# Causal attention with two heads over the 128 rows of TensorE, and the mask laid into each bank first

### What does this kernel compute?

```python
x = x + L0_attn(layernorm(x));  x = x + L0_ffn(layernorm(x))
x = x + L1_attn(layernorm(x));  x = x + L1_ffn(layernorm(x))

def L0_attn(X):                       # X: 4 x 512 x 256
    Xn = (X - mu) * rsqrt(var + EPS) * ln_g + ln_b
    Q, K, V = (split_heads(Xn @ W + b) for W, b in ((Wq, bq), (Wk, bk), (Wv, bv)))   # 16 heads of 16
    scores = einsum('bhqd,bhkd->bhqk', Q, K) / sqrt(16)
    A = softmax(where(causal, scores, -inf))
    return einsum('bhqk,bhkd->bhqd', A, V) @ Wo + bo
```

### What does the change do?

The first layer's attention becomes a function of its own. The lowest product (low times low) goes; the three that remain and the two rows of maxima make 50 rows, and two heads stand at rows 0 and 64 of one stack. The scores of two heads go to two banks, one after the other. The mask is no longer a 128-column matmul on the diagonal behind the scores, but one of the bank's whole width in front of them. PSUM gives three banks to first scores and to both transposes, which had a bank of their own. The projection stores each part as often as it is used (three for q, three for k), with features ordered so that the heads of a block lie next to each other; the weights' columns are put in that order on the host. DVE's loop is unrolled.

```diff
+Q_PARTS, K_PARTS = (0, 0, 1), (0, 1, 0)
+WIDE = (3, 2, 1, 0)
+NARROW = ()
+def causal_attention(nc, tag, ident, ident_bf, mask_q, mask_wide, q_dram, k_dram, v_dram, att_dram, heads, pitch,
+                     scale):
...
+    of_parts = len(Q_PARTS) * hd
+    neg_row = of_parts
+    depth = neg_row + 2
...
+        ps_1 = s.psum("ps_1", [P, 3, S])
...
+                for dram, stack in ((q_dram, qs), (k_dram, ks)):
+                    for m in range(2):
+                        head = g * hu % of_block + m
+                        src = dram[g * hu // of_block].rearrange("a (d x) t -> (a d) x t", x=of_block)
+                        sp.dma_start(stack[z][m * half:m * half + of_parts, :, :].bitcast(F32),
+                                     src[:, head:head + 3:2, bass.ds(b * S, S)]).then_inc(qk_loaded[z], 16)
...
+                for m in range(2):
+                    for r in range(2):
+                        row, first = m * half + neg_row + r, (2 * m + r) * 2 * CT
+                        sp.dma_start(qs[u.slot][row:row + 1, :, :].bitcast(F32),
+                                     neg_t[first:first + 2 * CT, :]).then_inc(neg_loaded[u.slot], 16)
...
+                each = (r,) if i >= 2 else (0, 1)
+                outs = [ps_1[:, bank_of(place + m), 0:len(each) * w] for m in range(2)]
+                if i in WIDE:
+                    for m in range(2):
+                        pe.matmul(outs[m], ident_bf[:, :], masks(i), start=True, stop=False)
+                for a, r in enumerate(each):
+                    for m in range(2):
+                        at = slice(m * half, m * half + of_parts)
+                        ins = pe.matmul(outs[m][:, a * w:(a + 1) * w], qs[z][at, r, i * P:(i + 1) * P],
+                                        ks[z][at, r, 0:w], start=i not in WIDE,
+                                        stop=i not in NARROW and (i not in WIDE or a == len(each) - 1))
...
+                for m in range(2):
+                    at = slice(m * half, m * half + depth)
+                    ins = pe.matmul(ps_2[:, n % 2, m, 0:S - off(j)], ks[z][at, r, j * P:(j + 1) * P],
+                                    qs[z][at, r, off(j):S], start=True, stop=True)
...
+                scores_q(u, 3, 0, 0, maxima(8))
+                scores_k(v, 0, 0)
+                values(t, 2)
+                scores_q(u, 3, 1, 2, maxima_and_output(9))
+                scores_k(v, 0, 1)
+                scores_q(w, 2, 0, 4, maxima(11))
+                scores_k(v, 1, 0)
+                values(t, 3)
+                scores_q(w, 2, 1, 6, maxima(13))
+                scores_k(v, 1, 1)
+                turn_maxima(u, maxima(14))
+                scores_q(w, 1, 0, 10, maxima_and_copy(16))
+                scores_k(v, 2, 0)
+                values(v, 0)
+                scores_k(v, 2, 1)
+                scores_q(w, 0, 0, 12, maxima(17))
+                scores_k(v, 3, 0)
+                turn_output(t, before_output)
+                values(v, 1)
+                scores_k(v, 3, 1)
...
+                for m in range(2):
+                    bank = ps_1[:, bank_of(place + m), 0:len(each) * w]
+                    if i in WIDE or i in NARROW:
+                        out = mx[:, m, each[0]:each[-1] + 1, i]
+                        ins = dve.tensor_reduce(out, bank.rearrange("p (h w) -> p h w", w=w), AX_X, ALU.max)
...
+                for m in range(2):
+                    dve.tensor_scalar(neg[:, m, 0, :, :], mx[:, m, :, :], -1.0, None, ALU.mult)
...
+                    for place, part in enumerate(stacked[j] if stacked else ()):
+                        sp.dma_start(dst[:, place].rearrange("k p t -> p k t")[:, :, bass.ds(c * CHUNK, CHUNK)],
+                                     (hi, lo)[part][:, j, :, :].bitcast(F32)).then_inc(qk_stored, 16)
...
-                wait(act, qk_stored, c * 64)
+                wait(act, qk_stored, c * 16 * n_stores)
```

More of the change, by code:

```diff
@@ L45, in sem, with make_constants @@
         return self.ctx.enter_context(self.nc.semaphore(f"{self.tag}_{name}"))
[L51 removed]
+def make_constants(nc, x_dram, x_sb, ident, ident_bf, mask_q, mask_wide):
     with ExitStack() as ctx:
@@ L66, in _ @@
         def _(pool):
-            for t in (ident, ident_bf, mask_q):
+            for t in (ident, ident_bf):
                 pool.memset(t[:, :], 0.0).then_inc(filled, 1)
-            pool.wait_ge(filled, 3)
+            pool.memset(mask_q[:, :, :], 0.0).then_inc(filled, 1)
+            pool.memset(mask_wide[:, :], 0.0).then_inc(filled, 1)
+            pool.wait_ge(filled, 4)
             for t in (ident, ident_bf):
@@ L72, in _ @@
                                    pattern=[[-1, P]], channel_multiplier=1).then_inc(shaped, 1)
-            pool.affine_select(out=mask_q[:, :], in_=mask_q[:, :], compare_op=ALU.is_ge, fill=NEG, base=0,
+            for n, width in enumerate((P, 2 * P, 4 * P)):
+                for a in range(0, S, width):
+                    diagonal = mask_q[:, n, a + width - P:a + width]
+                    pool.affine_select(out=diagonal, in_=diagonal, compare_op=ALU.is_ge, fill=NEG, base=0,
+                                       pattern=[[-1, P]], channel_multiplier=1).then_inc(shaped, 1)
+            diagonal = mask_wide[:, S - P:S]
+            pool.affine_select(out=diagonal, in_=diagonal, compare_op=ALU.is_ge, fill=NEG, base=0,
                                pattern=[[-1, P]], channel_multiplier=1).then_inc(shaped, 1)
-            pool.wait_ge(shaped, 3)
+            pool.wait_ge(shaped, 2 + 4 + 2 + 1 + 1)
 def wait(eng, sem, n):
@@ L146, in token_tile, with project_qkv @@
     return x[:, bass.ds(n, 1), :].rearrange("p o d -> p (o d)")
-def project_qkv(nc, tag, x_sb, ident, w, affine, q_dram, k_dram, v_dram, heads, pitch):
+def project_qkv(nc, tag, x_sb, ident, w, affine, q_dram, k_dram, v_dram, heads, pitch, stacked=None):
     hd = D // heads
@@ L194, in project_qkv @@
         NQ = 2 * KD
+        n_stores = sum(len(parts) for parts in stacked) if stacked else 4
         @block.sync
@@ L210, in body @@
                     sp.wait_ge(lo_done, c * NQ + (j + 1) * KD)
-                    for part, t in enumerate((hi, lo)):
+                    for place, part in enumerate(stacked[j] if stacked else ()):
+                        sp.dma_start(dst[:, place].rearrange("k p t -> p k t")[:, :, bass.ds(c * CHUNK, CHUNK)],
+                                     (hi, lo)[part][:, j, :, :].bitcast(F32)).then_inc(qk_stored, 16)
+                    for part, t in enumerate(() if stacked else (hi, lo)):
                         sp.dma_start(dst[part].rearrange("(k p) t -> p k t", p=P)[:, :, bass.ds(c * CHUNK, CHUNK)],
@@ L218, in _ @@
             chunks(sp, body)
-            sp.wait_ge(qk_stored, 16 * 4 * NCH)
+            sp.wait_ge(qk_stored, 16 * n_stores * NCH)
             sp.wait_ge(v_stored, 16 * NCH)
@@ L257, in body @@
                     norm(c + 1)
-                wait(dve, qk_stored, c * 64)
+                wait(dve, qk_stored, c * 16 * n_stores)
                 for n in range(NQ):
@@ L736, in _, with loop, off, width @@
             loop(dve, body)
-PARTS_16 = [(((0, 0), (16, 1), (32, 0), (48, 1)), ((0, 0), (16, 0), (32, 1), (48, 1)))]
+Q_PARTS, K_PARTS = (0, 0, 1), (0, 1, 0)
[3 more added lines that the diff above has]
+                     scale):
+    hu = heads * UF // D
+    hd = D // heads
+    nt = CT * hu
+    nx = nt // 2
+    rows = hu * pitch
+    half = P // 2
+    of_block = heads // KD
+    of_parts = len(Q_PARTS) * hd
+    neg_row = of_parts
+    depth = neg_row + 2
+    with ExitStack() as ctx:
+        s = Scope(nc, ctx, tag)
+        qs = [s.sbuf(f"qs{z}", [P, 2, S], F32R) for z in range(SLOTS)]
+        ks = [s.sbuf(f"ks{z}", [P, 2, S], F32R) for z in range(SLOTS)]
+        vs = [s.sbuf(f"vs{z}", [P, CT, rows]) for z in range(SLOTS)]
+        pt = s.sbuf("pt", [P, nt, S])
+        masked_scores = s.sbuf("masked_scores", [P, 2, S])
+        mx = s.sbuf("mx", [P, 2, 2, CT])
+        neg = s.sbuf("neg", [P, 2, 2, 2, CT], F32R)
+        neg_t = s.sbuf("neg_t", [2 * nt, P])
+        osb = s.sbuf("osb", [rows, S])
+        rsum = s.sbuf("rsum", [P, CT, hu, 1])
+        att = s.sbuf("att", [P, CT, UF])
+        ps_1 = s.psum("ps_1", [P, 3, S])
+        ps_2 = s.psum("ps_2", [P, 2, 2, S])
+        ps_o = s.psum("ps_o", [rows, S])
+        ones_set = [s.sem(f"ones_set{z}") for z in range(SLOTS)]
+        qk_loaded = [s.sem(f"qk_loaded{z}") for z in range(SLOTS)]
+        v_loaded = [s.sem(f"v_loaded{z}") for z in range(SLOTS)]
+        neg_loaded = [s.sem(f"neg_loaded{z}") for z in range(SLOTS)]
+        s1_done = s.sem("s1_done")
+        max_done = s.sem("max_done")
+        neg_ready = s.sem("neg_ready")
+        neg_turned = s.sem("neg_turned")
+        neg_copied = s.sem("neg_copied")
+        s2_done = s.sem("s2_done")
+        exp_done = s.sem("exp_done")
+        exp_seen = s.sem("exp_seen")
+        masked = s.sem("masked")
+        pv_done = s.sem("pv_done")
```

(281 more changed lines are left out.)

5 lines of the change are left out of this document (2 added, 3 removed).

### What does the profiler show before the change?

The page is one execution under the profiler, slowest core; times in us unless marked ns, Lnnn a source line. Parts: engine busy times, 40 slices in busy tenths (PEclk is TensorE's granted clock), DMA queues, the critical chain, the costliest instruction groups (busy, mean ns, idle before and its releaser), DMA issues. The chain is left out here.

```text
span 1639.2 us, 23544 instructions
## 1 busy us (share of the span) xinstructions
PE 1298.8 (79%) x6028; PEld 910.2 (56%) x6028; DVE 783.0 (48%) x2451; ACT 378.5 (23%) x746; POOL 382.5 (23%) x478
## 2 busy tenths in 40 slices
PE   3859999648899999796997637136799999999960
PEld 2435555436688887553554624123576777777740
DVE  6746666268422312253442564011455665565646
ACT  1205555333121201132332111000122222222210
POOL 0042222423100000001001106735133333333320
PEclk9959999869999999898998758557799999999985
DMA  3698795411970000056452002212899999999959
GB/s 107 225 174 117 119 125 86 104 49 66 324 224 1 0 0 0 26 217 173 127 137 77 29 1 78 110 58 82 236 306 292 306 316 305 302 318 306 314 182 327
DMA packets 189717, 260.04 MB, mean 159 GB/s; under 512 B 43887, under 2 KB 119375, under 8 KB 189655
## 3 DMA queue, kind: packets, MB, share of 16 engines
q1 hardware_dynamic: 141847, 190.33, 43.1%
q10 hardware_dynamic: 35568, 34.74, 7.0%
q0 software_dynamic: 12240, 34.23, 5.8%
HBM read 173.11 MB, written 85.78 MB: 158 GB/s over the span
## 5 line engine op out<-in xcount | busy, mean ns | idle before, releaser
L1553 PE MATMUL experts_ps_gu<-experts_wgu,experts_xt 128*128 128x352 f32 x636 | 218.4, 466 | 4.7 <-DMA experts_wgu<-L_ffn_w_gate_up 3.5
L1689 POOL DMA_INDIRECT y_parts<-experts_y,experts_at x159 | 152.5, 959 | 284.1 <-DVE experts_y L1645 281.0
L701 DVE TENSOR_REDUCE att_mx<-att_ps 128x1 f32<-128x512 f32 (+3 forms) x240 | 151.6, 654 | 135.1 <-PE att_ps L568 66.7
L564 PE MATMUL att_ps<-att_ks,att_qs 96*128 96x512 f32 (+4 forms) x384 | 156.7, 474 | 31.1 <-DMA att_ks<-k_parts 28.2
L1574 PE MATMUL experts_ps_y<-experts_wd,experts_ht 96*128 96x256 f32 x636 | 164.2, 381 | 0.0
L661 ACT ACTIVATE att_pt<-att_ps 128x1024 f32<-128x1024 f32 (+3 forms) x160 | 121.8, 765 | 135.4 <-PE att_ps L586 135.4
L1553 PEld LDWEIGHTS experts_ps_gu<-experts_wgu,experts_xt 128*128 128x128 f32 x636 | 121.2, 192 | 49.8 <-DMA experts_wgu<-L_ffn_w_gate_up 3.9
L1596 ACT ACTIVATE experts_xt<-experts_ps_x 128x256 f32<-128x256 f32 x159 | 60.9, 383 | 346.0 <-PE experts_ps_x L1542 227.9
L564 PEld LDWEIGHTS att_ps<-att_ks,att_qs 96*128 96x128 f32 (+1 forms) x384 | 78.2, 206 | 94.8 <-issue 61.6
L1383 POOL DMA_INDIRECT x_sorted<-all_rows,moe_slots x96 | 94.9, 988 | 112.6 <-DVE moe_slots L1376 84.2
L586 PE MATMUL att_ps<-att_qs,att_ks 128*128 128x512 f32 (+3 forms) x384 | 108.6, 379 | 10.1 <-DMA att_qs<-att_neg_t 9.0
(11 more groups left out here) (202 smaller groups left out, 2081.9 us busy)
## 6 DMA issues: line engine op xcount, KB each, us to landing
experts_wgu<-L_ffn_w_gate_up SPq DMA_DIRECT2D x159, 352.0 KB
experts_wd<-L_ffn_w_down SPq DMA_DIRECT2D x159, 176.0 KB
experts_x<-x_sorted ACTq DMA_DIRECT2D x159, 136.0 KB
x_sorted<-mlp_w_empty SPq DMA_DIRECT2D x26, 816.0 KB, 10.6
att_qs<-q_parts SPq DMA_DIRECT2D x112, 128.0 KB, 3.5
att_ks<-k_parts SPq DMA_DIRECT2D x112, 128.0 KB, 5.3
combine_got<-y_parts ACTq DMA_DIRECT2D x24, 512.0 KB, 9.5
q_parts<-qkv_hi SPq DMA_DIRECT2D x8, 512.0 KB, 2.9
```

Source lines behind the costliest of these rows:

```text
L564: ins = pe.matmul(out, qs[a][z][0:rows_a, h, i * P:(i + 1) * P], ks[a][z][0:rows_a, h, 0:width(i)], start=a == 0, stop=a == last_part and ...
L701: dve.tensor_reduce(mx[:, hs[0]:hs[-1] + 1, i], ps_1[:, (u.c * ng + g) % 2, 0:len(hs) * width(i)] .rearrange("p (h w) -> p h w", h=len(hs) ...
L1553: ins = pe.matmul(ps_gu[:, u.bank, 0:2 * FE], xt[:, u.bank, k, :], wgu[u.slot][:, k, :], start=k == 0, stop=k == KD - 1)
L1689: pool.indirect_dma_start(out=parts_dram[:, :], out_offset=bass.IndirectOffsetOnAxis(ap=at[u.slot][:, 0:1], axis=0), in_=y[u.slot][:, :], ...
```

### How long did it take before?

| | us |
|---|---|
| median of 3 runs (lowest to highest) | 1646.02 (1645.59 to 1658.35) |
| profiled execution, its own time | 1640.9 |
| span of the profile | 1639.2 |
| busy PE / DVE / ACT / POOL over the span | 1298.8 / 783.0 / 378.5 / 382.5 |
| attention of the first layer, first score matmul | from 99.5 |

### What happened to the run time?

Slower: a run takes 3.9% more time than it did.

The changed kernel takes 1713.25 us (median of 10 runs, 1700.3 to 1727.01) against 1646.9 us before (also 10 runs): ratio 1.0386 (95% interval 1.0348 to 1.0424), 66 us slower. The profiled execution took 1716.68 us, its span is 1714.9 us.

What follows compares the result with a forecast made beforehand. The prediction took PE to set the pace of the first layer's attention. From 1646 us it took 24 for sixteen shorter units, added 7 for projection stores and took 2 for first loads: 1627, so about 1628 us, range 1606 to 1650.

Steps and rivals of the forecast that it cites:

- The two heads overlap: First attention, PE: score matmuls of two heads overlap, a 512-column pair of second scores taking 0.35 us instead of 0.64.
- PE needs about 10.2 us a unit, DVE 8.5: First attention, work per unit: PE about 10.2 us after savings and wider masks, DVE 8.5 us instead of 7.6.
- A unit takes 10.2 us, as PE and DVE wait for each other only at times: First attention: a unit falls by 1.5 us from 11.7 us, saving 24 us over sixteen units.
- The clock: First attention, PE: the forecast has no term for the granted clock; its paces came from the kernel before.
- The other side, as it was named: First attention: pairs do not overlap, wider masks add 19 us, plus 5 us: 1670 us; chance of slower 0.1.
- Wider masks cost 1.2 us a unit: First attention, PE: 3072 more mask columns a unit cost 1.2 us at the pace of the 512-column scores.
- Projection 7 us more, first loads 2 us less: Before attention: storing three parts of q and k adds 7 us in all; attention's smaller first loads save 2 us.

### Why was the prediction wrong?

**Main cause.** The prediction was 1628 us; 1713 us were measured, 66 us slower than before instead of 18 us faster. The change let TensorE fall out of its full clock in the first attention: 1.00 before, 0.80 after, swinging between 1.2 and 2.4 GHz. Two things of the change do it together. It ties PE to DVE's reductions: in a unit (four heads of one sequence), 12.8 us at full clock, PE stands still 2.4 us, 1.3 us of it for DVE. With DVE's maxima cut to 128 columns and PE's matmuls as they were, the clock was 1.00 and the kernel took 1656.4 us; with PE's waits filled with repeated mask matmuls the clock was 1.00 and it took 1677.5 us, 36 us less for more work. And it cut the rows that a score matmul covers, from 96 and 128 to 48 and 50 a head. That was tested without overlap: with both heads on the same rows the clock was 0.52 and the kernel took 1826 us, and the same matmuls over 96 and 128 rows, zeros of q on the added ones, ran at 1.00 and took 1685 us.

**The sum of the 66 us.** The attention holds 58 us more, the projection and the first loads 2 us; the last 6 us lie behind them, in stages whose code is the same, and are not explained. Of the 58 us, 53 are units that take 14.8 us instead of 11.4 over the stage, and 5 are its start, ahead of GpSimd's first instruction. At full clock the trace has a unit in 12.8 us. By that one unit, an estimate, about (12.8 - 11.4) x 16 = 22 us come from PE and DVE waiting for each other and (14.8 - 12.8) x 16 = 32 us from the low clock. Of the 85 us between forecast and measurement, by the same estimate, (12.8 - 10.2) x 16 = 42 us are the waits and 32 us the clock.

Point by point:

- *The two heads overlap*: right. A pair of second scores with 512 columns took 0.33 us where 0.35 were predicted and 0.64 measured before.
- *PE needs about 10.2 us a unit, DVE 8.5*: right. At full clock PE has 10.4 us of work in a unit and DVE 8.0; with DVE's maxima cut to 128 columns a unit took 11.55 us, 1.09 of them waits: 10.5 us of work.
- *A unit takes 10.2 us, as PE and DVE wait for each other only at times*: the first step that failed. It took PE's work as the unit's time and gave the waits nothing; they are 2.4 us, and the unit takes 12.8 us even at full clock. (The 11.7 us that it was to save from were read off one repeat; the mean of the stage before is 11.4.) A pair fills two of three banks and DVE is told once both are full; PE may start the next pair only when DVE has emptied one. So filling and reducing in part take turns: PE waits 0.56 and 0.73 us for DVE, and DVE is busy only 8.0 of 12.8 us. Another 0.93 us goes to ACT's copy of the turned maxima, which now holds one of the three banks and had a bank of its own. The Trainium skill, "TensorEngine Tiling (Array Packing)", section "PSUM Bottleneck", warns that tiling speeds up TensorE and not the emptying of PSUM; this trace agrees, with those 0.56 and 0.73 us.
- *The clock*: the second step that failed, and the one by which the kernel lost most against the kernel before: a unit of 14.8 us on the mean of the stage instead of 12.8. The sum was made at a clock of 1.00, read off a kernel in which PE was busy 98% of the time on tall matmuls, and no case was kept in which a change that frees PE loses it. The Trainium skill, "TensorE: Matmul & The Clock Gate", section "A second HAM failure mode: psum-queue depth-cycling", tells of a kernel that cycles through PSUM banks, idles briefly between groups of matmuls and swings between the two levels; here the trace agrees, with stretches of 4 us at 0.50 and at 1.00. The same page of the Trainium skill, in "What's actually happening", has the clock follow how busy PE has been. By the records' busy time that does not hold here: with both heads on the same rows 153.74 busy us of 160 went with 0.52, and 137.02 with 1.00, the difference being rows of zeros.
- *The other side, as it was named* (pairs that do not overlap, 1670 us): not what happened. They overlap; put on the same rows, where they cannot, the heads took the kernel to 1826 us.
- *Wider masks cost 1.2 us a unit*: not measured at the full clock, and wrong in sign where the clock is at stake. With 128-column masks put back, the kernel took 1747 us, 34 us more, at a clock of 0.52. The wide masks are matmuls over all 128 rows; that it is their rows, and not their columns or their place in front of the scores, was not shown by itself.
- *Projection 7 us more, first loads 2 us less*: right in sign. Attention began 4.6 us later, the first scores 2.2 us later.

Open: how the overlapped pairs themselves count for the clock. With wide masks and no waits for DVE they held it at 1.00; with 128-column masks and no waits for DVE it was 0.52. A pair whose matmuls cover more rows was not tried, nor were more than three banks. The waits alone were enough in one other case: the kernel before, with every reduction of the first attention done twice, fell to 0.80 and took 1719.58 us. The reason of the 9.5 us in the experts' stage of the profiled execution was not looked for.

### What carries over to other kernels?

Before counting what a change saves on TensorE, ask whether the engine keeps its full clock with what is left: matmuls over fewer rows, with waits in between, cost here more than the work saved. Useless matmuls in the waits won 36 us back, and rows of zeros 141 us in a version without overlap. When two heads share the array, plan the banks too: a pair needs two at a time, and with three in all, PE and DVE here took turns for part of the unit instead of overlapping. Put the granted clock of the stage next to PE's busy time; a full busy share with a clock of 0.50 is not an engine at its limit.

### What did the runs show of the hardware?

- The rows that matmuls cover counted for the granted clock, even where the added rows held zeros of q: with the same columns, banks and order it went from 0.52 to 1.00 and the kernel from 1826 to 1685 us.
- PE was busy 96% of a stage and stayed at 1.2 GHz for nearly all of it (153.74 of 160 us at 0.52).
- Added matmuls made a kernel faster: 5120 columns a unit more, 36 us less.
